# A convolution block on eight cores: three residual terms to ScalarE, two samples' statistics to ScalarE sums, and one transfer for the row factor parts

## The chip, the cores and the metric

The kernel runs on the 8 cores of one Trainium2 chip. Each core takes 8 of the 64 samples and exchanges nothing with the others. The metric is device time in microseconds (us) of the slowest core. The kernel before takes 152.08 us, the median of three runs (151.91 to 152.32). A core has five engines with a queue each: TensorE (PE, matmuls), VectorE (DVE), ScalarE (ACT), GpSimd (POOL), and SyncE (SP), which here only issues DMA transfers. Queues run in order and meet through semaphores.

## The reference

```python
def _gn(v, G=32, eps=1e-5):            # group norm, no affine part
    g = v.reshape(B_, G, C_ // G, H_, W_)
    m = jnp.mean(g, axis=(2, 3, 4), keepdims=True); s = jnp.var(g, axis=(2, 3, 4), keepdims=True)
    return ((g - m) / jnp.sqrt(s + eps)).reshape(v.shape)

def _L0_conv_ref(x, Wa, ba, Wp, bp, temp, denom_bias):
    res = x                                                   # x is (64, 128, 64, 25); 8 heads of 16 channels
    w = jnp.einsum('nctv,oc->notv', x, Wa) + ba[None, :, None, None]
    w = w.reshape(N, H, hd, T, V).transpose(0, 1, 3, 4, 2).reshape(N, H, T * V, hd)
    w_sq = w * w
    denom = jnp.maximum(jnp.cumsum(w_sq, axis=2), 1e-12)
    tmp = jnp.sum(w_sq / denom + denom_bias, axis=-1) * temp
    Pi = jax.nn.softmax(tmp, axis=2)
    dots = jnp.cumsum(w_sq * Pi[..., None], axis=2) / (jnp.cumsum(Pi, axis=2) + 1e-08)[..., None]
    y = -(w * Pi[..., None]) / (1.0 + dots)
    ...
    y = jnp.einsum('nctv,oc->notv', y, Wp) + bp[None, :, None, None] + res
    return jax.nn.relu(y)

x = x + _L0_conv_ref(_gn(x), Wa, ba, Wp, bp, temp, denom_bias)
```

## The kernel before

A sample is one tile of 128 channels (partitions) by 1600 positions. Almost every step works on halves of 800 positions, or on quarters of 400; samples 0 and 7 take some steps in finer pieces. `chunks` gives the cuts of the attention part (quarters for sample 7), `out_chunks` those of the output part (quarters for all).

The steps of one sample n, by their names in the program:
- `stats.n` (VectorE): mean and variance of each channel, four `bn_stats` of 400 positions and one `bn_aggr`. A group of samples g (`STATS`: 0; 1; 2 and 3; 4 and 5; 6 and 7) then goes through `mean.g` (TensorE), `devsq.g` (ScalarE), `var.g` (TensorE), `rstd.g` (ScalarE), `mr.g` (VectorE), `bias.g` (TensorE), `biasw.g` (ScalarE); `scalewa.n` scales the matrix Wa for the sample.
- `wide.n.h` (TensorE, `w_unit`): the first projection of half h, then `sq.n.h` and `cw.n.h` (ScalarE), its square and its copy. The next `wide` may not start before both have read the unit.
- `cum.n.h` (VectorE, running sum), `lnc.n` and `expc.n` (ScalarE, the reciprocal through a logarithm), `ratio.n` (VectorE), `heads.n` (TensorE, sum over a head), then the softmax: `max.n`, `rowmax.n`, `maxh.n`, `ebias.n`, `exph.n`, `sums.n`, `chs.n`, `d.n`, `lnd.n`, `lnu.n`.
- Two factors, e and u, stand in 128 rows of 100 positions and have to be spread to all channels. Each is cut into three bf16 parts (`erest`, `elo`, `urest`, `ulo` on GpSimd). For samples 1 to 6 the parts go to HBM and come back in 96 rows by DMA (`oute`, `stacke`, `outu`, `stacku` on SyncE); `erow` and `urow` (TensorE) spread them. Samples 0 and 7 are spread without DMA.
- `a.n.c` and `scan.n.c` (VectorE), `lng.n.c`, `expg.n.c` (ScalarE), `y.n.c` (GpSimd, one piece on VectorE).
- The output, in quarters, through the two banks of `out_unit`: `resp.n.c` (TensorE) multiplies a scaled identity (`residual[n]`, made by `resid.n` on GpSimd) with x and opens the sum in the bank, `proj.n.c` (TensorE) adds the second projection, and `relu.n.c` (ScalarE, samples 0 to 5) or `final.n.c` (VectorE, samples 6 and 7) empties it. `addx` (GpSimd) and `store` (SyncE) follow.

`fill` is a matmul on zeros whose result nobody reads. The order on each engine is a list of these names in `ORDER`, written out by hand; nothing else sets it. All DMAs of a core are issued by SyncE.

## Time and profile before

| | |
|---|---|
| three runs | 152.08 us median (151.91 to 152.32) |
| the profiled execution | 152.34 us; span of its slowest core 150.8 us |
| spans of the eight cores | 147.6 to 150.8 us |
| busy: PE, DVE, ACT, POOL | 126.7, 121.3, 102.7, 82.2 us |

The span is the time from the first to the last instruction of a core; the other 1.54 us of the profiled execution lie outside it. Busy time counts overlapping instructions of an engine once. The rows of a timeline have a start, a duration, the engine, the line, the operation with its tiles, and in brackets the idle time before it and what ended that; consecutive instructions often overlap by 0.1 us or so, and so the distance between two starts is shorter than a duration.

### The profile page before, as it was taken

The page shows a single profiled execution, that of the slowest core. Times are in us where ns is not written, and L with a number is a line of the kernel's source. Part 1 is how long each engine was busy: PE and PEld are TensorE (multiplying, and loading weights), DVE is VectorE, ACT ScalarE, POOL GpSimd, SP SyncE. Part 2 cuts the span into 40 slices and gives each one's busy share as a digit, 9 for nine tenths or more (in the row PEclk, how much of TensorE's full clock was granted, in tenths as well). Part 3 has the DMA queues.
Part 4 walks back from the last instruction along what each step waited for, and adds up shares of the span by engine and source line. Part 5 has one row for each costly group of instructions (what it writes and reads, how often), then busy time and mean ns, then how long its engine had stood idle before and what let it go on. Part 6 is the DMA issues. An engine that isn't in the chain of part 4 may idle for free.

```text
span 150.8 us, 3441 instructions; the slowest of 8 cores (147.6 to 150.8 us)
## 1 busy us (share of the span) xinstructions
PE 126.7 (84%) x973; PEld 82.8 (55%) x973; DVE 121.3 (80%) x157; ACT 102.7 (68%) x167; POOL 82.2 (54%) x106
## 2 busy tenths in 40 slices
...
GB/s 84 235 311 290 327 357 324 58 7 0 2 0 4 0 41 58 15 17 78 59 29 29 98 53 43 98 74 47 183 128 69 65 208 421 68 215 7 20 406 228
DMA packets 9826, 17.94 MB, mean 119 GB/s; under 512 B 5488, under 2 KB 7536, under 8 KB 9808
## 3 DMA queue, kind: packets, MB, share of 16 engines
...
q8 instruction: 8, 0.13, 0.4%
...
HBM read 9.33 MB, written 8.40 MB: 118 GB/s over the span
## 4 chain that ended last, share of the span: by engine, by line
PE 52%; DVE 16%; issue 14%; ACT 9%; DMA 4%; DVEq 1%; ACTq 0%; SPq 0%
PE w_unit L502 13%; PE out_unit L609 10%; PE out_unit L618 10%; DVE g L927 5%; PE scan_unit L553 5%; DMA x<-in_x 4%; PE scan_unit L542 3%; DVE cum L866 3%; PE out_unit L442 2%; PE head_ps L519 2%; DVE bn L847 2%; ACT g L667 2%; DVE cum L874 2%; ACT cum L682 2%; PE head_ps L442 1%
## 5 line engine op out<-in xcount | busy, mean ns | idle before, releaser
L502 PE MATMUL w_unit<-x,wa_scaled 128*128 128x512 f32 (+1 forms) x64 | 31.9, 631 | 5.3 <-ACT w L673 3.7
L825 POOL TENSOR_TENSOR w<-w,r 128x800 f32<-128x800 f32 (+1 forms) x17 | 31.7, 1867 | 6.7 <-ACT r L722 6.7
L609 PE MATMUL out_unit<-x,residual 128*128 128x400 f32 x64 | 27.4, 514 | 0.0
L618 PE MATMUL out_unit<-w,wp_neg 128*128 128x400 f32 x64 | 26.7, 511 | 0.2 <-POOL w L825 0.2
L502 PEld LDWEIGHTS w_unit<-x,wa_scaled 128*128 128x128 f32 x64 | 13.4, 230 | 17.6 <-issue 17.2
L847 DVE BATCH_NORM_STATS2 bn<-x 128x6 f32<-128x400 f32 x32 | 16.1, 563 | 8.4 <-DMA x<-in_x 8.3
L830 POOL TENSOR_TENSOR w<-w,x 128x800 f32<-128x800 f32 x12 | 22.6, 1884 | 0.1
L714 ACT ACTIVATE scan_unit<-g,s_chan 128x800 f32<-128x800 f32 (+1 forms) x18 | 15.5, 860 | 5.8 <-DVE g L927 5.0
L667 ACT ACTIVATE g<-w_unit,bias_w 128x800 f32<-128x800 f32 x16 | 14.8, 925 | 6.2 <-PE w_unit L502 6.0
L722 ACT ACTIVATE r<-scan_unit 128x800 f32<-128x800 f32 (+1 forms) x18 | 13.8, 766 | 7.5 <-PE scan_unit L553 5.4
L927 DVE TENSOR_TENSOR_SCAN g<-g,spare_ps 128x800 f32<-128x800 f32 (+1 forms) x10 | 16.2, 1623 | 1.0 <-DVE g L917 0.9
L673 ACT ACTIVATE w<-w_unit,bias_w 128x800 f32<-128x800 f32 x16 | 14.9, 930 | 1.8 <-PE w_unit L502 1.8
L741 ACT ACTIVATE w<-out_unit,bias_o 128x400 f32<-128x400 f32 x24 | 14.1, 591 | 2.6 <-PE out_unit L618 2.6
L866 DVE TENSOR_TENSOR_SCAN cum<-g,cum,spare_ps 128x800 f32<-128x800 f32 x8 | 15.0, 1878 | 0.8 <-ACT g L667 0.8
L866 DVE TENSOR_TENSOR_SCAN cum<-g,spare_ps 128x800 f32<-128x800 f32 x8 | 14.5, 1812 | 1.1 <-ACT g L667 1.1
L874 DVE SCALAR_TENSOR_TENSOR cum<-cum,g 128x1600 f32<-128x1600 f32 (+2 forms) x10 | 14.7, 1475 | 0.8 <-ACT cum L682 0.8
L618 PEld LDWEIGHTS out_unit<-w,wp_neg 128*128 128x128 f32 x64 | 11.2, 190 | 6.7 <-issue 0.8
L927 DVE TENSOR_TENSOR_SCAN g<-g,s_chan,spare_ps 128x800 f32<-128x800 f32 (+1 forms) x8 | 14.2, 1773 | 0.5 <-DVE g L917 0.5
L678 ACT ACTIVATE cum<-cum,ln_floor 128x1600 f32<-128x1600 f32 (+2 forms) x10 | 13.7, 1372 | 0.2 <-DVE cum L866 0.2
L609 PEld LDWEIGHTS out_unit<-x,residual 128*128 128x128 f32 x64 | 10.7, 190 | 4.7 <-issue 1.4
L682 ACT ACTIVATE cum<-cum 128x1600 f32<-128x1600 f32 (+2 forms) x10 | 12.7, 1271 | 0.1
L917 DVE SCALAR_TENSOR_TENSOR g<-g,scan_unit 128x800 f32<-128x800 f32 x10 | 9.7, 973 | 1.3 <-PE scan_unit L553 1.2
...
## 6 DMA issues: line engine op xcount, KB each, us to landing
...
stack_e<-bounce SPq DMA_DIRECT2D x6, 150.0 KB, 2.3
...
stack_u<-bounce SPq DMA_DIRECT2D x6, 150.0 KB, 2.4
...
```

Of the source, the lines that this page charges most:

```text
L502: mm = nc.tensor.matmul(w_unit[:, lo:hi], wa_scaled[n][:, :], xt[n][:, h * HALF + lo:h * HALF + hi], start=True, stop=True)
L609: nc.tensor.matmul(z_at(n, c)[:, lo:hi], residual[n][:, :], xt[n][:, at + lo:at + hi], start=True, stop=False, skip_group_check=True)
L618: mm = nc.tensor.matmul(z_at(n, c)[:, lo:hi], wp_neg[:, :], wt[n][:, at + lo:at + hi], start=False, stop=True, skip_group_check=True)
L667: act.activation(half(gt[n], h), w_unit[:, 0:HALF], ACT.Square, bias=bias_w[:, n:n + 1]).then_inc(wsq_done, 1)
L682: act.activation(cut(cum[n], h), cut(cum[n], h), ACT.Exp, scale=-1.0).then_inc(rcum_done, halves(h))
L714: act.activation(in_unit(scan_unit, n, c), by_quarter(gt[n], n, c), ACT.Ln, scale=s_chan[:, n, 0:1]).then_inc(lng_done, 1)
L825: pool.tensor_tensor(chunk(wt[n], n, c), chunk(wt[n], n, c), chunk(rt[n], n, c), ALU.mult).then_inc(y_pool, 1)
L830: pool.tensor_tensor(chunk(wt[n], n, c), chunk(wt[n], n, c), chunk(xt[n], n, c), ALU.add).then_inc(x_added, 1)
L847: piece = dve.bn_stats(bn[:, n, q, :], xt[n][:, q * QUARTER:(q + 1) * QUARTER])
L866: dve.tensor_tensor_scan(half(cum[n], h), half(gt[n], h), unused(HALF) if n in CUM_BESIDE_PSUM else half(gt[n], h), cum[n][:, HALF - 1:HAL ...
L874: dve.scalar_tensor_tensor(out=cut(cum[n], h), in0=cut(cum[n], h), scalar=RATIO_MAX, in1=cut(gt[n], h), op0=ALU.min, op1=ALU.mult).then_in ...
L927: dve.tensor_tensor_scan(gt[n][:, lo:hi], gt[n][:, lo:hi], unused(hi - lo) if n in SCAN_BESIDE_PSUM else gt[n][:, lo:hi], gt[n][:, lo - 1: ...
```

## The change

Three things are changed, and the orders of all five engines are written anew.

1. `RES_ON_PE` shrinks from all samples to 0 to 4. For samples 5 to 7 `resp.n.c` and `resid.n` go, and ScalarE writes rstd·x + bias (for 6 and 7 with 1 + rstd) into the bank of `out_unit` (`res.n.c`, 128x400, from SBUF to PSUM); `proj.n.c` waits for it and adds to it. `relu` and `final` then leave out the bias.
2. `STATS_ON_ACT` holds samples 4 and 6: for them `stats.n` goes from VectorE. ScalarE runs `statsum.n` (sum of x₀ − x over 1600 positions) and `statsq.n` (sum of its square), and GpSimd makes mean and variance out of them in four instructions of one column (`statfin.n`).
3. The three parts of e and of u leave in one transfer in place of three: the buffer in HBM is laid out by partition, and the row of 300 numbers of a partition is one piece. The transfer waits for the last part.

The rest is order. `fill` stood five times at the start of TensorE's list (10 matmuls); now three stand there (`fillh.0.2`, `fill.2.1`, `fills.0.2`, 6 matmuls), none ahead of the first `mean`.

```diff
-RES_ON_PE = [0, 1, 2, 3, 4, 5, 6, 7]
+RES_ON_PE = [0, 1, 2, 3, 4]
+STATS_ON_ACT = [4, 6]
...
-            def e_part_out(n, p):
...
-                sp.dma_start(bounce[0, n % 2, p].rearrange("r j c -> j r c"), parts_e[n % 2][:, p, :]).then_inc(e_out[n], 16)
+            def e_parts_out(n):
+                sp.wait_ge(e_lo_done, n + 1)
+                for i in [i for i in DMA_SAMPLES if i < n and i % 2 == n % 2][-1:]:
+                    sp.wait_ge(e_stacked[i], 16)
+                sp.dma_start(bounce[0, n % 2], parts_e[n % 2][:, :, :]).then_inc(e_out[n], 16)
...
-                pe.wait_ge(mv_done, hi)
+                pe.wait_ge(mv_done, sum(i < hi for i in STATS_ON_DVE))
+                if any(i < hi for i in STATS_ON_ACT):
+                    pe.wait_ge(shift_done, 4 * sum(i < hi for i in STATS_ON_ACT))
...
+            def sum_of_x(n):
+                act.wait_ge(x_loaded[n], 16)
+                act.activation(wt[n][:, :], xt[n][:, :], ACT.Identity, bias=xt[n][:, 0:1], scale=-1.0,
+                               accum_out=shift_sum[:, n:n + 1]).then_inc(sum_done, 1)
+            def sum_of_squares(n):
+                act.wait_ge(sum_done, STATS_ON_ACT.index(n) + 1)
+                act.activation(wt[n][:, :], xt[n][:, :], ACT.Square, bias=xt[n][:, 0:1], scale=-1.0,
+                               accum_out=shift_sq[:, n:n + 1]).then_inc(sq_sum_done, 1)
...
+            def shifted_stats(n):
+                i = STATS_ON_ACT.index(n)
+                pool.wait_ge(sum_done, i + 1)
+                pool.tensor_scalar(shift_mean[:, n:n + 1], shift_sum[:, n:n + 1], 1.0 / TV, 1.0, ALU.mult,
+                                   ALU.mult).then_inc(shift_done, 1)
...
+                pool.wait_ge(sq_sum_done, i + 1)
+                pool.wait_ge(shift_done, 4 * i + 3)
+                pool.tensor_scalar(mean_var[:, n, 1:2], shift_sq[:, n:n + 1], 1.0 / TV, shift_mean[:, n:n + 1], ALU.mult,
+                                   ALU.subtract).then_inc(shift_done, 1)
```

`residual_sum`, which runs `res.n.c`, was there before but had no sample:

```python
def residual_sum(n, c):
    if c == 0:
        act.wait_ge(bias_o_done, group_of(n) + 1)
        act.wait_ge(rstd1_done, group_of(n) + 1)
    ...
    wait_out_unit(act, n, c)
    share = rstd if n in FINAL_ON_ACT else rstd1
    act.activation(z_at(n, c), out_chunk(xt[n], n, c), ACT.Identity, bias=bias_o[:, n:n + 1],
                   scale=share[:, n:n + 1]).then_inc(res_done, 1)
```

TensorE's list at its start, before: `L442` with `zeros` is a fill, L481 and L482 are `var.0`, L502 is `wide.0.0`, the last row is `bias.0`.

```order
L442 MATMUL out_unit<-zeros 128x504 x2
L442 MATMUL spare_ps<-zeros 128x504 x4
L442 MATMUL out_unit<-mean_var,early 128x1 x2
L481 MATMUL out_unit<-mean_var,early 128x1
L482 MATMUL out_unit<-dev_sq,early 128x1
L442 MATMUL out_unit<-zeros 128x504 x2
L502 MATMUL w_unit<-x,wa_scaled 128x512
L502 MATMUL w_unit<-x,wa_scaled 128x288
L442 MATMUL out_unit<-mr,early 128x1
```

The same place after (L431 is the old L442, L493 is `wide`):

```order
L431 MATMUL out_unit<-mean_var,early 128x1 x2
L472 MATMUL out_unit<-mean_var,early 128x1
L473 MATMUL out_unit<-dev_sq,early 128x1
L431 MATMUL out_unit<-mr,early 128x1
L493 MATMUL w_unit<-x,wa_scaled 128x512
L493 MATMUL w_unit<-x,wa_scaled 128x288
```

`bias.0` moved ahead of `wide.0.0`, and the eight fill matmuls around `mean.0` and `var.0` are gone.

ScalarE's list around sample 1's first projection, before: L667 is `sq`, L673 is `cw`, L638 is `devsq.2`, L646 and L648 are `rstd.2`, L682 is the second half of `expc.0`.

```order
L667 ACTIVATE g<-w_unit,bias_w 128x800
L638 ACTIVATE dev_sq<-out_unit 128x2
L673 ACTIVATE w<-w_unit,bias_w 128x800
L646 ACTIVATE lvar<-out_unit,eps_gn 128x2
L648 ACTIVATE rstd<-lvar 128x2
L682 ACTIVATE cum<-cum 128x801
L673 ACTIVATE w<-w_unit,bias_w 128x800
L667 ACTIVATE g<-w_unit,bias_w 128x800
```

The same place after (L669 `sq`, L675 `cw`, L628 `statsum.4`, L633 `statsq.4`, L695 `exph.0`):

```order
L669 ACTIVATE g<-w_unit,bias_w 128x800
L675 ACTIVATE w<-w_unit,bias_w 128x800
L628 ACTIVATE w,shift_sum<-x 128x1600
L640 ACTIVATE dev_sq<-out_unit 128x2
L669 ACTIVATE g<-w_unit,bias_w 128x800
L648 ACTIVATE lvar<-out_unit,eps_gn 128x2
L650 ACTIVATE rstd<-lvar 128x2
L695 ACTIVATE parts_e,esum<-head_ps,ebias 128x100
L633 ACTIVATE w,shift_sq<-x 128x1600
L675 ACTIVATE w<-w_unit,bias_w 128x800
```

Both sums of sample 4 stand between the first `cw` of sample 1 and its second; `exph.0` now comes ahead of `cw.1.1`, and `expc.0` is done before sample 1 begins.

ScalarE's list after the last `relu` of sample 4, before: L741 is `relu`, L693 `exph.7`, L722 `expg`, L714 `lng`, L698 `chs.7`.

```order
L741 ACTIVATE w<-out_unit,bias_o 128x400 x2
L693 ACTIVATE parts_e,esum<-head_ps,ebias 128x100
L722 ACTIVATE r<-scan_unit 128x800
L741 ACTIVATE w<-out_unit,bias_o 128x400
L714 ACTIVATE scan_unit<-g,s_chan 128x2x400
L698 ACTIVATE s_chan<-head_ps 128x2
L741 ACTIVATE w<-out_unit,bias_o 128x400
L722 ACTIVATE r<-scan_unit 128x800
```

The same place after (L743 `relu`, L735 `res`, L724 `expg`, L716 `lng`, L695 `exph.7`):

```order
L743 ACTIVATE w<-out_unit,bias_o 128x400 x2
L735 ACTIVATE out_unit<-x,bias_o,rstd 128x400 x2
L724 ACTIVATE r<-scan_unit 128x800
L743 ACTIVATE w<-out_unit 128x400
L716 ACTIVATE scan_unit<-g,s_chan 128x2x400
L743 ACTIVATE w<-out_unit 128x400
L735 ACTIVATE out_unit<-x,bias_o,rstd 128x400
L695 ACTIVATE parts_e,esum<-head_ps,ebias 128x100
L724 ACTIVATE r<-scan_unit 128x800
```

Four quarters of residual term per sample stand between the `relu`, `lng` and `expg` of the last three samples, each behind whatever the list has before it.

## Rows read from the trace of the kernel before

**Rows 1.** The page: busy time, share and count by engine.

```profile
PE 126.7 (84%) x973; PEld 82.8 (55%) x973; DVE 121.3 (80%) x157; ACT 102.7 (68%) x167; POOL 82.2 (54%) x106
```

**Rows 2.** Windows, slowest core: stretch, length, busy by engine, granted clock, DMA share, GB/s.

```profile
0.00:60.00 60.00, 45.41 (x280) 30.80 (x281) 45.51 (x73) 35.34 (x60) 16.07 (x42) 0.91 0.43 131
60.00:112.00 52.00, 48.40 (x424) 30.74 (x420) 50.31 (x54) 49.39 (x77) 38.76 (x44) 1.00 0.26 68
112.00:146.00 34.00, 32.87 (x275) 21.23 (x274) 25.47 (x32) 17.98 (x32) 27.34 (x22) 1.00 0.41 154
```

**Rows 3.** Timeline of VectorE, the stats of sample 3.

```profile
19.92 2.01 DVE L847 BATCH_NORM_STATS2 bn<-x 128x6 f32<-128x400 f32 x4
22.03 0.26 DVE L850 BATCH_NORM_AGGREGATE mean_var<-bn 128x2 f32<-128x24 f32 x1
```

**Rows 4.** Groups by form: count, busy us, mean ns, idle before.

```profile
L609 PE MATMUL out_unit<-x,residual 128*128 128x400 f32 x64 | 27.4, 514 | 0.0
...
L682 ACT ACTIVATE cum<-cum 128x1600 f32<-128x1600 f32 x6 | 9.2, 1533 | 0.1
...
L714 ACT ACTIVATE scan_unit<-g,s_chan 128x400 f32<-128x400 f32 x4 | 2.4, 596 | 3.1 <-DVE g L927 3.1
...
L693 ACT ACTIVATION_READ_ACCUMULATOR parts_e<-head_ps,ebias 128x1 f32 x8 | 1.6, 200 | 0.0
```

**Rows 5.** Waits of VectorE from 112 to 146: releaser, total, times, longest.

```profile
DVE w L943 <- PE out_unit L618: 2.1, 3, 0.8
DVE g L917 <- PE w_unit L542: 1.9, 2, 1.1
DVE parts_u L909 <- ACT D L702: 1.7, 1, 1.7
```

**Rows 6.** Waits of ScalarE from 28 to 60.

```profile
ACT g L667 <- PE w_unit L502: 3.7, 4, 1.8
ACT w L673 <- PE w_unit L502: 1.8, 2, 1.3
```

**Rows 7.** Timeline of ScalarE: rstd.0, and the last instruction.

```profile
11.82 0.20 ACT L648 ACTIVATE rstd<-lvar 128x1 f32<-128x1 f32 x1
...
142.59 0.50 ACT L722 ACTIVATE r<-scan_unit 128x400 f32<-128x400 f32 x1 [1.31 <-PE scan_unit L553]
```

**Rows 8.** Timeline of VectorE: last scan and last final.

```profile
139.12 1.05 DVE L927 TENSOR_TENSOR_SCAN g<-g,spare_ps 128x400 f32<-128x400 f32 x1 [0.17 <-DVE g L917]
...
144.68 1.31 DVE L943 SCALAR_TENSOR_TENSOR w<-out_unit,bias_o,x 128x400 f32<-128x400 f32 x2 [0.84 <-PE out_unit L618]
```

**Rows 9.** Timeline of TensorE: projections early, and a fill.

```profile
24.07 3.00 PE L502 MATMUL w_unit<-x,wa_scaled 128*128 128x512 f32 x4 [2.06 <-ACT w L673]
...
27.57 0.60 PE L442 MATMUL out_unit<-zeros 128*128 128x504 bf16 x2
...
29.12 1.58 PE L502 MATMUL w_unit<-x,wa_scaled 128*128 128x512 f32 x4 [0.24 <-ACT w L673]
...
40.80 2.52 PE L502 MATMUL w_unit<-x,wa_scaled 128*128 128x512 f32 x4
```

**Rows 10.** The chain that ended last: start, duration, engine, line.

```profile
122.28 0.74 PE out_unit L609 x2
123.02 0.67 PE out_unit L618 x2
```

**Rows 11.** Timeline of GpSimd: the same small instruction twice.

```profile
65.11 0.19 POOL L774 TENSOR_SCALAR minus_ebias<-ebias 128x1 f32<-128x1 f32 x1 [0.33 <-DVE ebias L889]
...
75.77 1.62 POOL L774 TENSOR_SCALAR minus_ebias<-ebias 128x1 f32<-128x1 f32 x1 [1.51 <-DVE ebias L889]
```

**Rows 12.** Spans and mean granted clock of cores.

```profile
core 1: 150.8 us, clock 0.965
...
core 4: 148.6 us, clock 0.991
```

**Rows 13.** Waits of SyncE.

```profile
SPq L394 <- DMA bounce<-parts_e: 10.0, 5, 2.9
```

More of the change, by code:

```diff
@@ L51 @@
     "PE": """
-        fill.2.1 fill.2 fill.2 mean.0 var.0 fill.2.1 wide.0.0 bias.0 mean.1 var.1 wide.0.1 bias.1 wide.1.0
-        mean.2 fill.2.1 var.2 wide.1.1 bias.2 heads.0 wide.2.0 mean.3 rowmax.0 wide.2.1 var.3 sums.0 bias.3
-        wide.3.0 erow.0.0 heads.1 wide.3.1 erow.0.1 rowmax.1 mean.4 var.4 wide.4.0 sums.1 urow.0.0 bias.4
-        wide.4.1 urow.0.1 heads.2 wide.5.0 erow.1.0 rowmax.2 resp.0.0 proj.0.0 resp.0.1 erow.1.1 wide.5.1
-        sums.2 proj.0.1 resp.0.2 heads.3 urow.1.0 proj.0.2 rowmax.3 wide.6.0 resp.0.3 urow.1.1 sums.3
@@ L62 @@
-        proj.4.1 rowmax.7 urow.5.0 resp.4.2 resp.4.3 proj.4.2 proj.4.3 urow.5.1 erow.6.0 resp.5.0 proj.5.0
-        sums.7 resp.5.1 erow.6.1 proj.5.1 resp.5.2 urow.6.0 proj.5.2 resp.5.3 proj.5.3 resp.6.0 urow.6.1
-        erow.7.0 resp.6.1 proj.6.0 proj.6.1 erow.7.1 erow.7.2 resp.6.2 proj.6.2 urow.7.0 resp.6.3 proj.6.3
-        erow.7.3 urow.7.1 resp.7.0 urow.7.2 proj.7.0 resp.7.1 proj.7.1 urow.7.3 resp.7.2 resp.7.3 proj.7.2
-        proj.7.3
+        mean.0 var.0 bias.0 wide.0.0 mean.1 fillh.0.2 var.1 wide.0.1 wide.1.0 bias.1 fill.2.1 mean.2 heads.0
@@ new lines @@
+        wide.1.1 rowmax.0 var.2 fills.0.2 sums.0 erow.0.0 bias.2 wide.2.0 mean.3 erow.0.1 wide.2.1 var.3
+        heads.1 rowmax.1 wide.3.0 bias.3 sums.1 urow.0.0 wide.3.1 mean.4 urow.0.1 var.4 heads.2 erow.1.0
+        bias.4 rowmax.2 wide.4.0 erow.1.1 sums.2 resp.0.0 proj.0.0 resp.0.1 proj.0.1 urow.1.0 resp.0.2
+        wide.4.1 heads.3 urow.1.1 proj.0.2 rowmax.3 erow.2.0 resp.1.0 wide.5.0 erow.2.1 resp.0.3 sums.3
+        proj.0.3 proj.1.0 wide.5.1 urow.2.0 heads.4 resp.1.1 rowmax.4 proj.1.1 urow.2.1 wide.6.0 erow.3.0
@@ L67 @@
+        urow.6.0 proj.5.2 sums.7 proj.5.3 urow.6.1 erow.7.0 erow.7.1 proj.6.0 erow.7.2 proj.6.1 erow.7.3
+        urow.7.0 proj.6.2 urow.7.1 proj.6.3 urow.7.2 proj.7.0 proj.7.1 urow.7.3 proj.7.2 proj.7.3
     """,
     "ACT": """
[L69 to L71 removed]
@@ L77 @@
[L77 to L80 removed]
+        devsq.0 rstd.0 scalewa.0 biasw.0 sq.0.0 devsq.1 cw.0.0 rstd.1 scalewa.1 lnc.0.0 sq.0.1 cw.0.1
```

136 lines of the change are left out of this document (64 added, 72 removed).

## The prediction

> **What bounds the kernel now.** I read the page first, then windows over three stretches, then the waits of each engine in them, then timelines at the places where the change acts. On the page TensorE is busy 126.7 us, VectorE 121.3, ScalarE 102.7 [rows 1]. Such averages hide the stages. From 60 to 112 us three engines are nearly full together: VectorE 50.31 of 52 us, ScalarE 49.39, TensorE 48.40 [rows 2]. From 112 to 146 TensorE alone is full, 32.87 of 34, with VectorE at 25.47 and ScalarE at 17.98 [rows 2]. In the first 60 us nobody is full: VectorE has 45.51, ScalarE 35.34. So VectorE leads up to about 112 us, and then TensorE works off what it owes of the output part. The reader should see that order: a relief of VectorE counts early, a relief of TensorE counts late.
>
> The last stretch also shows what cannot go. The last scan of sample 7 ends at 139.12 + 1.05 = 140.17, the last `final` at 144.68 + 1.31 = 145.99 [rows 8]; those 5.8 us are the drain (lng, urow, expg, y, proj, final of one quarter), and the store follows to 150.8. The change touches neither.
>
> **The statistics.** `stats` of one sample costs VectorE 2.01 + 0.26 = 2.27 us [rows 3]; two go, 4.5 us. Both stood in the first 60 us, ahead of the stretch in which VectorE is full, and everything behind them on VectorE moves up; I count all of it: -4.5. What is late next is ScalarE. It gets four instructions of 1600 columns with an accumulator. No such instruction stands in the trace; the nearest rows are an Exp of 1600 columns, 1.53 us, and the accumulator's read, 0.20 [rows 4]: 4 x 1.73 = 6.9 us. Per sample that is 3.5 us of ScalarE for 2.27 of VectorE. From 28 to 60 us ScalarE waited 3.7 + 1.8 = 5.5 us for the first projection [rows 6], and the new list puts the four sums exactly there, between `sq` and `cw` of samples 1 to 3. Queued behind a sum are the `cw` that frees `w_unit` for the next `wide`, and `lnc` for VectorE's `ratio`. At best 5.5 of the 6.9 hide and 1.4 stay, at worst all 6.9 stay, since from 60 to 112 ScalarE has only 2.6 us free. A gap is rarely met exactly; I take three quarters of the 5.5 as used: 6.9 - 4.1 = 2.8 us lost.
>
> GpSimd's eight one-column instructions: the nearest row is 0.19 us, once 1.62 us for the same form [rows 11], so 1.5 to 13 us in all; three `resid` go. GpSimd is busy 16.07 of the first 60 us [rows 2], and nobody needs the statistics of 4 to 7 before `mean.3` and `mean.4`. I take 0. Without that cover each stall of 1.62 would delay `elo` or `y`.
>
> **The residual terms.** Twelve `resp` go from TensorE, all from the last stretch. In the chain that ended last one takes 0.74 us when it follows other work and its `proj` 0.67 [rows 10]; over all 64 matmuls the mean of one is 0.514 with overlap [rows 4]. With 0.70 for a pair: 12 x 0.70 = 8.4 us off an engine that had 32.87 of 34. TensorE then needs 24.5 there, less than VectorE's 25.47, and so the 8.4 cannot all be had. What can be had is what VectorE waited for TensorE's queue: 2.1 (`final` for `proj`), 1.9 (`a` for `erow`, which stood behind `resp` and `proj`) and 1.7 (`lnu.7` for `lnd.7`, which stands in ScalarE's list behind `relu`s that wait for `proj`), together 5.7 us [rows 5]. Part of it is dependency and stays; the 1.9 falls on samples 5 and 6, where `resp` of sample 4 is still on TensorE. I take 3.5 of 5.7: -3.5. Bounds 0 and -5.7.
>
> ScalarE gets twelve `res` of 400 columns, SBUF to PSUM; the same shape and direction is 0.596 us [rows 4], 7.2 us in sum. It had 16 us free from 112 to 146 and keeps 8.8; cost 0 on the path, if it is never held where it shouldn't be (a rival below). The handover is longer: `proj` now waits for another engine. Two quarters in flight need res 0.6, proj 0.67, relu 0.6 and three handovers of some 0.15 (the idle of 0.17 before a dependent scan [rows 8]), 2.3 us a bank, 1.15 us a quarter; TensorE's resp and proj took 1.41. So no loss there.
>
> **The order at the start.** `mr.0` and `bias.0` come ahead of `stats.1` and `wide.0.0`. rstd.0 ends at 12.02 [rows 7], and so `sq.0.0` can't begin much sooner than before; the loads of x still pace VectorE. `expc.0` no longer waits behind sample 1's projection, which lets `heads.0` run some us sooner, but that head start only pays if VectorE has less idle time in total. I take 0, bounds -1.5 and +1. Eight of ten fill matmuls stood in idle time of TensorE at the start; I take 0 for them, the other end is a rival.
>
> **One transfer for three parts.** SyncE waited 10.0 us for parts to land, five times, 2.9 at most [rows 13], but among the waits of TensorE there is none on a transfer. The first two parts now leave only with the third, which was the one that was waited for. 24 issues fewer. I take 0; bounded by the 2.9 us wait, once, and by -1.
>
> **Sum.** 150.8 - 4.5 - 3.5 + 2.8 = 145.6 us of span. 1.54 us lie outside the span, so 147.1 against the profiled 152.34; the median of the runs is 0.26 lower than that execution: 146.9 us.
>
> **Rivals.** First, both reliefs pay in full: 5.5 hidden of ScalarE's sums and all 5.7 of VectorE's waits gone. 150.8 - 4.5 - 5.7 + 1.4 = 142.0, or 143.3 us. For it speaks that the new lists interleave the three full engines anew; against it that no stretch of the old trace has two engines above 97%.
>
> Second, ScalarE becomes the bound to 112 us. It had 35.34 + 49.39 = 84.7 us of work by then against VectorE's 95.8; after the change 91.6 against 91.3, and ScalarE has hardly begun when `rstd.0` ends at 12.02 [rows 7]. Then VectorE's 4.5 bring nothing, and ScalarE's 1.4 that find no gap come on top: 150.8 + 1.4 - 3.5 = 148.7, or 150.0 us. The Trainium skill (ScalarE: Activation LUTs, Rules for kernel authors) tells one to use VectorE and not ScalarE for adds and multiplies. This rival is that rule for this kernel, and the trace agrees on the price, 3.5 us against 2.27 a sample.
>
> Third, slower than before: ScalarE is held in the last stretch. `res.6.2` to `res.7.3` are six quarters that may write a bank only after a `final` on VectorE, and that stands there behind a scan of 1.05 us [rows 8] and is itself some 0.6 long. While ScalarE stands at such a `res`, the `lng` and `expg` of sample 7 behind it wait, and they are in the drain. Full price 1.65 a quarter; I take 1.3: 145.6 + 7.8 = 153.4, or 154.7 us. It decides from 0.9 us a quarter (5.2 us in all). For it: six of the twelve depend on VectorE. Against it: ScalarE had 16 us free there.
>
> Fourth, the clock. TensorE's first projections took 3.00 us and the one after the fill at 27.57 took 1.58; at 40.80 one took 2.52 again, and the granted clock of the first 60 us is 0.91 [rows 2, 9]. Before it rose TensorE had worked 3.00 us in one piece. With fills gone and `wide.2.0` behind ScalarE's sums, four more projections could run at 3.00: 4 x 1.42 = 5.7 us, 151.3, or 152.6; with a third of it hidden 150.7 us. The Trainium skill (TensorE: Matmul & The Clock Gate, Part 1) holds that the throttled clock is the default and that activity releases it, which is why the removal of fills speaks against the change. In the other direction, core 4, at clock 0.991, needed 148.6 us against 150.8 of core 1 at 0.965 [rows 12]: up to 2.2 us are the clock's, either way, and lie in my own range.
>
> **How the numbers follow.** Forecast 0.60 (own range 144.5 to 149.3), both in full 0.10, ScalarE bound 0.13, held ScalarE 0.11, clock 0.06. The range that leaves out no more than 2 in 10 reaches from 143.5 (into the first rival) to 151.4 (over the second and most of the fourth). 0.3%, about what can be told from no change, is 0.46 us. Faster: 0.60 + 0.10 + 0.11 + 0.02 = 0.83; the same 0.04 (edges of the second and fourth); slower 0.13.
>
> **What would show it.** Right: VectorE's busy time near 116.8, TensorE's near 117 to 118, ScalarE's near 115; VectorE still above 95% in the middle; the wait of `lnu.7` and those of `final` shorter. ScalarE bound: VectorE waits in the middle for `lnc`, `expc` or `sq`, over 4 us in sum. Held ScalarE: waits of `res` for `final` in the last 20 us of 0.9 each. Clock: projections of 3.00 us beyond 30 us. Wrong altogether: TensorE waiting for stacked factors, which I count at nothing.

## The result: 5% slower, and the profile after

The changed kernel takes 159.56 us, the median of four runs (158.82 to 160.56), against 152.00 for the kernel before beside it: 1.050 times as long, interval 1.046 to 1.054. The prediction was 146.9 us and faster. It has the wrong sign, and the time lies outside the range. In some executions the cores of one half of the chip run at a lower clock and end some per cent later; the ratios and, unless something else is said, the mean spans leave these out.

The page of the changed kernel: busy time by engine; the granted clock in 40 slices; GB/s in the same slices (one slice is 3.9 us); the chain that ended last, by line.

```profile
PE 119.8 (76%) x945; PEld 79.4 (50%) x945; DVE 120.7 (77%) x147; ACT 114.6 (73%) x187; POOL 79.6 (51%) x111
...
PEclk9999999567799999999999999999999955879999
...
GB/s 99 254 302 280 347 330 274 16 4 4 0 0 0 45 39 50 71 41 43 74 45 39 75 43 43 0 85 76 37 415 302 212 73 208 2 2 4 0 344 282
...
DMA x<-in_x 9%; PE out_unit L609 7%; PE w_unit L493 6%; DMA bounce<-parts_e 5%; DVE cum L885 5%; PE out_unit L600 4%; PE head_ps L510 4%; DVE g L946 3%; PE scan_unit L544 2%; PE scan_unit L533 2%; ACT cum L680 2%; PE head_ps L513 2%; ACT cu
```

Against [rows 1], TensorE's busy time fell by 6.9 us and ScalarE's rose by 11.9, both about as forecast. VectorE's fell by 0.6 only, and on six other cores it is 121.9 us or more. A transfer, `bounce<-parts_e`, has 5% of the chain. And the clock is low in a place where it had been full: the 33rd to 36th slice, 126 to 142 us. In the 8th to 11th slice it is low too, and there two projections ran long, one of them this row of TensorE (a `wide` takes 1.58 us at the full clock):

```profile
38.48 2.79 PE L493 MATMUL w_unit<-x,wa_scaled 128*128 128x512 f32 x4
```

In before the long ones beyond 30 us took 2.37 to 2.52. The fourth rival had named 3.00 as its sign, and this comes near it.

Windows of the slowest core of after, as in [rows 2]: stretch, length, busy of PE, PEld, DVE, ACT, POOL, granted clock, DMA share, GB/s.

```profile
0.00:60.00 60.00, 39.39 (x303) 27.70 (x304) 41.67 (x61) 38.45 (x66) 14.03 (x39) 0.91 0.42 131
60.00:112.00 52.00, 48.90 (x394) 31.14 (x393) 49.95 (x52) 48.71 (x73) 38.21 (x50) 1.00 0.20 52
112.00:146.00 34.00, 27.12 (x223) 18.08 (x220) 24.52 (x29) 23.01 (x44) 23.22 (x21) 0.85 0.44 145
```

The middle is as full as before. The loss starts at 112 us: no engine there is over 80%, so they wait for something in turn. The waits name it (releaser; total us, times, longest):

```profile
ACT w L743 <- PE out_unit L609: 7.5, 2, 6.7
...
DVE g L936 <- PE w_unit L533: 5.0, 2, 4.0
...
PE w_unit L533 <- DMA stack_e<-bounce: 4.4, 1, 4.4
```

Read from the bottom: TensorE waits for a transfer, VectorE's `a` for TensorE, and ScalarE's `relu.5.0` for a `proj` queued behind. SyncE's timeline (start, duration of the issue, line, transfer, count) shows where the transfer stood:

```profile
113.04 2.40 SPq L414 DMA_DIRECT2D out<-w  x3
115.67 1.09 SPq L385 DMA_DIRECT2D bounce<-parts_e  x1
117.45 0.66 SPq L414 DMA_DIRECT2D out<-w  x1
123.70 0.33 SPq L391 DMA_DIRECT2D stack_e<-bounce  x1
```

`oute.6`, 150 KB, is issued at 115.67, and SyncE can issue `stacke.6`, which waits for its landing, only at 123.70. TensorE in the meantime:

```profile
121.67 0.52 PE L533 MATMUL scan_unit<-stack_u,sel 96*128 96x100 bf16 x8 [0.42 <-ACT scan_unit L716]
126.60 0.83 PE L533 MATMUL w_unit<-stack_e,sel 96*128 96x100 bf16 x8 [4.41 <-DMA stack_e<-bounce]
127.35 1.56 PE L510 MATMUL head_ps<-cum,headw 128*32 128x100 f32 x32
```

The five other `oute` land in about 2.5 us, this one in 7.9. What differs is the row above it: three stores of 800 KB, 2.4 MB. At the 415 GB/s of that slice they need 5.8 us. They had begun 2.6 us before `oute.6`, so this estimate gives 5.8 + 2.5 - 2.6 = 5.7 us and leaves 2.2 of the 7.9 over; the next slice moved only 302 GB/s, and a fourth store was issued at 117.45. How the rest divides is not shown. And from 126.60 on TensorE works at the low clock: `heads.7`, the last row, takes 1.56 us where it takes 0.89 at the full one.

### The profile page after: what moved, and what is told of

Read it like the earlier page. It is cut to its first block, busy times and chain, and to the rows that moved or that the text cites. A ratio compares the mean times of both kernels' runs of the same rounds, so it can differ in the third digit from the quotient of the medians.

```text
span 157.3 us, 3365 instructions; the slowest of 8 cores (155.9 to 157.3 us)
## 1 busy us (share of the span) xinstructions
PE 119.8 (76%) x945; PEld 79.4 (50%) x945; DVE 120.7 (77%) x147; ACT 114.6 (73%) x187; POOL 79.6 (51%) x111
## 4 chain that ended last, share of the span: by engine, by line
PE 32%; DMA 16%; DVE 16%; issue 14%; ACT 11%; SPq 3%; POOL 3%; POOLq 1%; DVEq 1%; ACTq 0%
DMA x<-in_x 9%; PE out_unit L609 7%; PE w_unit L493 6%; DMA bounce<-parts_e 5%; DVE cum L885 5%; PE out_unit L600 4%; PE head_ps L510 4%; DVE g L946 3%; PE scan_unit L544 2%; PE scan_unit L533 2%; ACT cum L680 2%; PE head_ps L513 2%; ACT cum L684 2%; DMA stack_e<-bounce 2%; SPq L378 2%
## 5 line engine op out<-in xcount | busy, mean ns | idle before, releaser
L493 PE MATMUL w_unit<-x,wa_scaled 128*128 128x512 f32 (+1 forms) x64 | 30.4, 605 | 3.5 <-ACT w L675 2.5
L843 POOL TENSOR_TENSOR w<-w,r 128x800 f32<-128x800 f32 (+1 forms) x17 | 29.7, 1752 | 5.8 <-ACT r L724 5.8
L609 PE MATMUL out_unit<-w,wp_neg 128*128 128x400 f32 x64 | 29.2, 552 | 2.0 <-ACT out_unit L735 1.1
L848 POOL TENSOR_TENSOR w<-w,x 128x800 f32<-128x800 f32 x12 | 23.4, 1946 | 3.3 <-ACT w L743 3.3
L493 PEld LDWEIGHTS w_unit<-x,wa_scaled 128*128 128x128 f32 x64 | 13.3, 225 | 16.4 <-issue 15.7
L669 ACT ACTIVATE g<-w_unit,bias_w 128x800 f32<-128x800 f32 x16 | 14.8, 927 | 6.9 <-PE w_unit L493 6.7
L716 ACT ACTIVATE scan_unit<-g,s_chan 128x800 f32<-128x800 f32 (+1 forms) x18 | 15.5, 862 | 3.2 <-DVE g L946 2.6
L600 PE MATMUL out_unit<-x,residual 128*128 128x400 f32 x40 | 17.2, 515 | 0.2 <-ACT w L743 0.2
L893 DVE SCALAR_TENSOR_TENSOR cum<-cum,g 128x1600 f32<-128x1600 f32 (+2 forms) x10 | 16.4, 1652 | 1.2 <-ACT cum L684 1.2
L866 DVE BATCH_NORM_STATS2 bn<-x 128x6 f32<-128x400 f32 x24 | 12.1, 562 | 6.9 <-DMA x<-in_x 6.9
L675 ACT ACTIVATE w<-w_unit,bias_w 128x800 f32<-128x800 f32 x16 | 14.7, 922 | 0.1
L724 ACT ACTIVATE r<-scan_unit 128x800 f32<-128x800 f32 (+1 forms) x18 | 13.7, 760 | 0.6 <-PE scan_unit L544 0.5
L833 POOL TENSOR_TENSOR parts_u<-parts_u 128x100 f32<-128x100 f32 x8 | 4.3, 533 | 18.2 <-DVE parts_u L928 18.2
L743 ACT ACTIVATE w<-out_unit,bias_o 128x400 f32<-128x400 f32 x20 | 11.8, 595 | 0.1
L936 DVE SCALAR_TENSOR_TENSOR g<-g,w_unit 128x800 f32<-128x800 f32 (+1 forms) x8 | 6.1, 772 | 5.9 <-PE w_unit L533 5.0
```

What stands on the lines that cost most here:

```text
L493: mm = nc.tensor.matmul(w_unit[:, lo:hi], wa_scaled[n][:, :], xt[n][:, h * HALF + lo:h * HALF + hi], start=True, stop=True)
L600: nc.tensor.matmul(z_at(n, c)[:, lo:hi], residual[n][:, :], xt[n][:, at + lo:at + hi], start=True, stop=False, skip_group_check=True)
L609: mm = nc.tensor.matmul(z_at(n, c)[:, lo:hi], wp_neg[:, :], wt[n][:, at + lo:at + hi], start=False, stop=True, skip_group_check=True)
L669: act.activation(half(gt[n], h), w_unit[:, 0:HALF], ACT.Square, bias=bias_w[:, n:n + 1]).then_inc(wsq_done, 1)
L716: act.activation(in_unit(scan_unit, n, c), by_quarter(gt[n], n, c), ACT.Ln, scale=s_chan[:, n, 0:1]).then_inc(lng_done, 1)
L843: pool.tensor_tensor(chunk(wt[n], n, c), chunk(wt[n], n, c), chunk(rt[n], n, c), ALU.mult).then_inc(y_pool, 1)
```

## The experiments

The comparison of steps goes by two numbers: the ratio to the kernel before on the same chip, and the mean span over all cores, which was 149.1 us for before and 155.7 for after.

### The stores ahead of the factor parts

First theory: the stores ahead of `oute.6` hold it. Rival: merging the parts makes the transfer late.

```diff
 # e1, on after, SyncE's list
-... stacku.5 store.0 store.1 store.2 oute.6 store.3 stacke.6 outu.6 stacku.6 store.4
+... stacku.5 oute.6 stacke.6 outu.6 stacku.6 store.0 store.1 store.2 store.3 store.4
 # e2, on before: the parts merged, nothing else
-    oute.n.0 oute.n.1 oute.n.2   (outu likewise)
+    oute.n
 # e8, on e2: the stores ahead
-... oute.5 store.0 stacke.5 outu.5 oute.6 stacke.6 stacku.5 outu.6 stacku.6 store.1 store.2 ...
+... oute.5 stacke.5 outu.5 store.0 store.1 store.2 oute.6 stacke.6 stacku.5 outu.6 stacku.6 ...
```

> The changed kernel with one thing moved: the stores of samples 0 to 3 stand on SyncE behind the last factor transfer of sample 6 and no longer around it. Theory A (the transfer of sample 6's e parts takes 7.9 us because 2.4 MB of output were issued just ahead of it): that transfer takes 2.5 us again, TensorE's wait of 4.4 us and VectorE's of 4.0 at 122 to 127 us go, and with them the clock's fall behind them; 159.6 goes to about 151 (149 to 153). Rival B (ScalarE's residual terms are held behind each other in the last stretch): ScalarE still waits 5 us and more for out_unit, and the time stays at 157 or above. Rival C (the middle stretch lost what the end was to gain): between the two, 153 to 156.

> The kernel before with one part of the change alone: the three parts of e and u leave in one transfer, at the place in SyncE's list where the third part stood. All other orders, the residual terms and the statistics are those of before. All theories: no wait on a transfer appears on TensorE, 152 us within 0.5. If one transfer of 150 KB is by itself slower on the path, 153 or more.

> The kernel before with the one transfer, and with the stores of samples 0, 1 and 2 directly ahead of sample 6's e parts on SyncE, as in the changed kernel; all other lists of before. If 2.4 MB of output ahead of a small transfer hold it up, that transfer takes 6 to 8 us in place of 2.5, TensorE waits 2 to 5 us for stack_e at about 121 to 126 us, and the time is 155 (153.5 to 157). If the 7.9 us of the changed kernel had another cause, 152.2 within 0.5.

e1: 156.89 us, 1.034 (1.024 to 1.043), mean span 152.7: 3.1 us off the 155.7, and the wait for `stack_e` is gone from TensorE's list. The fall to about 151 us that was expected did not come, and the low clock behind the wait stayed: 0.73 to 0.96 from 124 to 134 us on seven of eight cores. e2: 1.0007 (0.996 to 1.005): merging as such costs nothing. e8: 158.42 us, 1.044 (1.038 to 1.049). On before's own code the three stores ahead of `oute.6` cost 6.3 us:

```profile
106.70 2.46 SPq L414 DMA_DIRECT2D out<-w  x3
109.32 1.16 SPq L385 DMA_DIRECT2D bounce<-parts_e  x1
116.85 0.33 SPq L391 DMA_DIRECT2D stack_e<-bounce  x1
```

The transfer lands after 7.4 us here too. But TensorE's long wait is another one:

```profile
PE scan_unit L533 <- DMA stack_u<-bounce: 5.1, 1, 5.1
```

In this list `stacku.5` stands behind `stacke.6`, which waits for the late `oute.6`, and so sample 5's other factor is late as well; in the changed kernel `stacku.5` was issued ahead of the stores. So both runs show that stores ahead of `oute.6` make it late and that this costs time. The 6.3 us are the price in before's list, and not the price in the changed one. The Trainium skill (DMA: Bandwidth & Descriptors, Queues, rings and completion order) states that on each DMA engine the descriptors of one issuing engine are consumed in ring order; the 7.9 and 7.4 us against 2.5 agree with it. What e1 leaves is 3.6 us of mean span more than before.

### Residual terms alone, statistics alone

```diff
 # e3, on before: res.5 to res.7 on ScalarE
-RES_ON_PE = [0, 1, 2, 3, 4, 5, 6, 7]
+RES_ON_PE = [0, 1, 2, 3, 4]
 # e4, on e2: statsum and statsq of 4 behind sq.1.1, of 6 behind expc.1;
 #     mean.3 later, behind wide.2.1, and devsq.3 later, behind sq.2.1
+STATS_ON_ACT = [4, 6]
 # e5, on e3, ScalarE's list: lnd.7 behind relu.5.2, two places earlier
```

> The kernel before with the residual terms of samples 5 to 7 on ScalarE alone, put into the old order of ScalarE behind the relu or scan that frees their bank. By the prediction's term the end comes 3.5 us sooner: 148.5 (147 to 150.5). Rival B (ScalarE is held): 153 to 157, with waits of ScalarE for out_unit of more than 5 us in sum in the last 25 us.

> The kernel before with the statistics of samples 4 and 6 as ScalarE sums (and the one transfer of e2, which e2 prices): the four sums stand behind the second square of sample 1 and behind the exponential of sample 1's sum. By the prediction's terms: VectorE 4.5 less, ScalarE 2.8 more, 150.3 (148.5 to 152). Rival C (ScalarE becomes the bound in the first 112 us): 153 to 155, with VectorE's waits for ScalarE longer by 3 us and more.

> The residual terms on ScalarE alone once more, but with the logarithm lnd.7 two places earlier in ScalarE's list, ahead of res.6.0. In the first run of this part VectorE waited 3.6 us for it. If order alone cost what that run lost, 2 to 2.7 us come back and the time is 153 (152.3 to 153.8). If TensorE's clock in the last 25 us is what costs (it fell there on every core, on none before), the time stays near 155 or falls by less than 1 us.

Both edits lose when put into before's order. e3: 155.68 us, 1.028 (1.022 to 1.034). e4: 157.25, 1.036 (1.027 to 1.045). Waits of TensorE in e3:

```profile
PE out_unit L617 <- ACT out_unit L732: 4.0, 4, 1.5
...
PE scan_unit L541 <- ACT scan_unit L713: 3.2, 3, 1.9
```

and of VectorE and TensorE in e4:

```profile
DVE D L917 <- ACT s_chan L700: 6.5, 2, 5.7
PE w_unit L493 <- ACT w L675: 6.1, 4, 3.6
```

In both, others now stand for ScalarE. In e3 `proj` waits for `res`. In e4 a chain forms, which begins with this row of TensorE:

```profile
36.88 3.00 PE L493 MATMUL w_unit<-x,wa_scaled 128*128 128x512 f32 x4 [3.55 <-ACT w L675]
```

ScalarE's two sums of sample 4 run from 31.16 to 34.69 us, `cw.2.0` comes behind them, and `wide.2.1` waits 3.55 us for it and then takes 3.00 us at the low clock instead of 1.58. `mean.3`, `var.3` and `sums.0` stand behind it in TensorE's list, so `chs.0` comes at 43.47 and VectorE's `d.0` has waited 5.7 us. e4 had also moved `mean.3` and `devsq.3`, and what that adds is not separated. `res.n.c` measured 0.67 to 0.69 us (predicted 0.596), a sum 1.63 and its read 0.20 (predicted 1.53 and 0.20). So the sizes were near; the price depends on where the list puts them. e5: 155.28, 1.022 (1.016 to 1.028): the place of `lnd.7` is worth 0.4 us in the median and 0.8 in mean span, not 2 to 2.7.

### The clock

```diff
 # e6, on before, TensorE's list: every fill out
 # e7, on e1: 8 fills around mean.0 and var.0, fill.6.1 behind wide.1.0, fills.0.4 for fills.0.2
 # e9, on e7, TensorE's list
-erow.6.0 heads.7 ... rowmax.7 urow.6.0 proj.5.2 sums.7 proj.5.3
+erow.6.0 fillh.7.4 heads.7 ... rowmax.7 fillw.2 urow.6.0 fillw.2 proj.5.2 sums.7 fillw.2 proj.5.3
+    def fill_scan_unit(k):
+        pe.wait_ge(a_done, count(6, 1))
+        for _ in range(k):
+            one(w_unit[:, FILL_AT:BANK], zeros[:, 0:C], zeros[:, FILL_AT:])
 # e11, on e9: 2 to 6 fills also ahead of wide.1.0, sums.0, erow.0.0, wide.2.1, rowmax.1, bias.3, urow.0.0, wide.3.1
```

> The kernel before with its five fill entries (ten matmuls on zeros) taken out of TensorE's list and nothing else changed. The prediction counted them at 0: 152.2 within 0.5. If they hold TensorE's clock up, some more cores show a granted clock under 0.85 between 20 and 60 us and the time is 153.5 to 155.

> The first run of this study (the changed kernel with the stores of samples 0 to 3 behind the factors) with fills put back: the eight of before around mean.0 and var.0, six in the gap of 2 us behind wide.1.0, four in place of two ahead of sums.0. If the clock between 20 and 60 us (0.74 to 0.91 there, 0.80 to 1.00 before) costs, it rises to 0.9 and more and the time falls from 156 to 153.5 (152.5 to 155). If it doesn't matter, 156 within 0.7.

> The kernel after with its stores behind the parts' transfers and with idle matmuls early, and now four idle matmuls (504 columns of zeros each) ahead of heads.7 and two each ahead of urow.6.0, proj.5.2 and proj.5.3, where TensorE idled for 1.1, 0.57, 0.47 and 0.41 us on the cores whose clock then fell. If the clock of the last stretch falls because of those pauses: granted clock of 0.95 or more after 120 us on all eight cores, and 148 to 150 us in all. If it falls for a cause that these pauses do not touch (the clock of the cores is then as before, 0.85 to 0.90 there on most of them): 155 to 156 us.

> The kernel after with late stores and the idle matmuls of the last stretch, and now idle matmuls also ahead of eight waits of the first 60 us (3 to 6 ahead of wide.1.0, wide.2.1 and wide.3.1, 2 elsewhere), where the slowest core's clock was 0.66 to 0.83 between 40 and 60 us. If what is left against the kernel before is this early clock on single cores: 0.95 or more from 20 to 60 us on all cores, the slowest core near the fastest one of the run without them (147 to 149), 149 to 151 us in all. If idle matmuls cannot hold it there, or ScalarE's and VectorE's own queues set that stretch: 153 to 155 us as without them.

e6: 1.005 (1.002 to 1.009), so before's fills are worth 0.7 us. e7: 155.70 us (expected 153.5). e7 and e9 have no ratio and are read by the mean span over all their executions, 151.3 for e7, and by single cores. Core 6 of e7 ended after 146.7 us, core 5 after 153.8. Their windows, core 6 first:

```profile
124.00:134.00 10.00, 8.48 (x91) 5.75 (x88) 7.98 (x12) 8.48 (x17) 7.51 (x9) 1.00 0.59 239
```

```profile
124.00:134.00 10.00, 7.45 (x66) 4.53 (x67) 8.22 (x9) 7.25 (x15) 8.96 (x7) 0.88 0.98 348
134.00:154.00 20.00, 13.25 (x121) 9.03 (x119) 11.12 (x18) 10.29 (x19) 9.31 (x8) 0.84 0.41 164
```

From 124 to 134 us six of e7's cores have 0.74 to 0.89, and the two with 1.00 are the two that end first. Ahead of the fall TensorE of core 5 paused four times, for 1.11, 0.57, 0.47 and 0.41 us, in the stretch where `resp` of sample 5 had stood before. The longest is ahead of `heads.7`:

```profile
124.98 0.89 PE L511 MATMUL head_ps<-cum,headw 128*32 128x100 f32 x32 [1.11 <-DVE cum L894]
```

It waits for VectorE's `ratio.7`, which is twice as long here as before (below); the other three wait for ScalarE's `lng` and `res`. With fills in those pauses (e9), a core as late as that one, core 0, kept the full clock:

```profile
124.00:134.00 10.00, 9.02 (x88) 4.97 (x85) 8.46 (x8) 7.54 (x15) 9.14 (x8) 1.00 0.83 297
134.00:150.00 16.00, 11.49 (x121) 7.57 (x120) 11.24 (x19) 10.75 (x20) 9.78 (x9) 1.00 0.49 197
```

All eight cores were at 1.00 from 124 to 134 us; mean span over all executions 149.7, 1.6 less than e7. So the fall in that stretch belongs to the pauses. The median of e9, 154.36 us, misses the expected 148 to 150, and from 134 to 150 us six cores still have 0.88 to 0.96. e11 adds more early fills: over all executions 149.2, 0.5 less than e9; mean span by the rule of the other runs 148.4, ratio 0.996 (0.992 to 1.001), level with before. The median of all its executions was 153.03 against 152.13. Here the changed kernel has come back to where it began, and the predicted gain is still missing.

### The two edits taken back in the mended order

```diff
 # e10, on e7: RES_ON_PE all; resp.5 to resp.7 back on TensorE, each some places ahead of its proj
 # e12, on e5: parts merged; 20 fills ahead of urow.6.1, proj.5.2, proj.6.1, proj.6.3, proj.7.0, urow.7.3, proj.7.2
 # e14, on e13 (below): STATS_ON_ACT empty, stats.4 ahead of stats.5, stats.6 ahead of stats.7
```

> The same late stores and early idle matmuls, without those of the last stretch, but with the residual products of samples 5 to 7 back on TensorE (twelve more steps of about 0.5 us there, twelve sums fewer on ScalarE); the statistics of 4 and 6 stay ScalarE's. If taking the products off TensorE is what leaves it idle enough for its clock to fall: granted clock near 1.0 after 120 us on nearly all cores and 149 to 151.5 us, so the statistics by themselves gain 1 to 3 us. If the fall belongs to the order of the early part or to the statistics on ScalarE: 154 to 156 us with the clock still under 0.9 at the end.

> Before's order with the parts in one transfer and the residual sums of 5 to 7 on ScalarE, statistics all on VectorE, and idle matmuls ahead of seven waits after 120 us (the kernel without them took 155.3). If the residual sums lose only because TensorE's clock falls in the pauses that they leave: granted clock 0.97 or more after 120 us and 150 to 151.5 us, level with before or a little faster. If they lose because TensorE and VectorE wait for ScalarE's sums (4.0 and 4.4 us of waits in the run without idle matmuls): 153.5 to 155.5 us even at the full clock.

> The same kernel with the statistics of samples 4 and 6 back on VectorE (stats.4 ahead of stats.5, stats.6 ahead of stats.7; ScalarE's four passes of 1.6 us and GpSimd's two steps gone). If the path runs through VectorE in the first 60 us: 3 to 4.5 us longer on the cores at full clock, VectorE busy 123 us. If ScalarE's queue sets that stretch: within 1 us of the kernel with the sums on ScalarE, or shorter.

e10: 159.74 us, 1.044 (1.037 to 1.051), mean span 155.1 against 151.3 of e7, although its clock was high at the end; expected were 149 to 151.5. A window of e10, core 5:

```profile
125.00:150.00 25.00, 21.28 (x167) 13.11 (x165) 15.37 (x21) 10.59 (x20) 16.54 (x15) 1.00 0.56 209
```

TensorE is the busiest engine there again. In this order, with my placing of the twelve, taking the residual terms back costs 3.8 us, near the step's 3.5. e12: 155.33, 1.021 (1.015 to 1.026), no better than e5 although its clock from 112 to 150 us was 0.94 to 1.00, against 0.91 to 0.98 in e5. Its six cores with the full clock from 124 to 134 us still end after 150.5 us in the mean, 1.4 more than before's. So in before's order the late clock alone is not what made them lose. Its early clock, 0.80 to 0.92 from 20 to 60 us, may have a part, and so may the waits for ScalarE; no run took these away by themselves.

e14: 159.70, 1.050 (1.046 to 1.054), mean span 155.7 against 149.0 and 148.6 of e13 and e15. The statistics of two samples on VectorE cost 6.7 us or more there, above the 3 to 4.5 of the theory, and the opposite of the rival. VectorE was busy 125.6 us, where 123 were expected and e15 has 120.0; the clock of the stretch from 60 to 112 us was 0.94, which takes part of it.

These figures are not the worth of the edits by themselves. An edit put into before's order loses 3.4 or 5 us (e3, e4), and an edit taken out of the new order loses 3.8 or 6.7 (e10, e14); each time the rest of the order stayed as it was written for the other case, and no run separates that from the edit. What the four do show is that the new order needs both edits. It had them in e11 and was only level with before, so the places at which something else in it costs time were still to be found.

### VectorE and GpSimd taking turns

VectorE's busy time should have dropped by 4.5. The groups of `ebias` (8 instructions of one column) stood at 2.9 us, mean 358 ns, before, and in e11:

```profile
L916 DVE SCALAR_TENSOR_TENSOR ebias<-top,c_row 128x1 f32<-128x1 f32 x8 | 5.4, 671 | 1.0 <-DVE top L910 0.3
```

The rows of VectorE in after (`ebias.6`; both halves of `ratio.7`, which took 1.87 us together before):

```profile
112.36 1.49 DVE L908 SCALAR_TENSOR_TENSOR ebias<-top,c_row 128x1 f32<-128x1 f32 x1
...
119.97 3.56 DVE L893 SCALAR_TENSOR_TENSOR cum<-cum,g 128x799 f32<-128x799 f32 x2
```

and of GpSimd beside them:

```profile
111.95 1.88 POOL L848 TENSOR_TENSOR w<-w,x 128x800 f32<-128x800 f32 x1
...
120.54 2.13 POOL L843 TENSOR_TENSOR w<-w,r 128x800 f32<-128x800 f32 x1 [0.51 <-ACT r L724]
122.64 2.61 POOL L848 TENSOR_TENSOR w<-w,x 128x800 f32<-128x800 f32 x1
```

`ebias.6` has one column and alone takes 0.22 us. It starts at 112.36 and ends at 113.85, where GpSimd's product, begun at 111.95, has just ended (113.83). With `ratio.7` the two go in turn: the first half from 119.97 (about 0.95 us), GpSimd's product behind it until 122.67, the second half behind that until 123.53, GpSimd's next behind that. All of these instructions read two tensors in SBUF. The scans, which read `spare_ps` in PSUM, keep their 1.88 us beside the same GpSimd products. The 1.62 us in [rows 11], which I had left as a stray, is the same thing from GpSimd's side: before's `ratio` ran from 75.52 to 77.34. The Trainium skill (SBUF — State Buffer, Who interferes with whom) states that a VectorE instruction with two SBUF inputs contends with a GpSimd instruction that reads SBUF, that the lock on their shared ports is exclusive, and that the order of issue decides who blocks. The trace agrees, with 1.49 against 0.22 us where GpSimd came first, and with 2.13 and 2.61 against 1.88 for GpSimd's products where VectorE did.

```diff
 # e13, e15 (the same kernel), on e11, VectorE's list
-... scan.5.1 ratio.7.0 ratio.7.1 a.6.0
+... scan.5.1 ratio.7 a.6.0
 # e17, on e15; e18, on e16: the maximum goes to a free column of head_ps
-        top = sb("top", [C, N])
+        top_ps = head_ps[:, CHAN_AT + 6:CHAN_AT + 6 + N]
-                dve.reduce_max(top[:, n:n + 1], row_ps, axis=AX.X)
+                dve.reduce_max(top_ps[:, n:n + 1], row_ps, axis=AX.X)
-                dve.scalar_tensor_tensor(out=ebias[:, n:n + 1], in0=top[:, n:n + 1], scalar=c_row[:, :],
+                dve.scalar_tensor_tensor(out=ebias[:, n:n + 1], in0=top_ps[:, n:n + 1], scalar=c_row[:, :],
 # e16, on before, TensorE's list: 18 fills ahead of wide.1.0, heads.0, wide.2.1, bias.3, wide.3.1, var.4
```

> The kernel with late stores and all idle matmuls, and with ratio.7 as one VectorE instruction of 1600 columns instead of two of 799 and 801. In the run without this, a product of two SBUF tensors by VectorE and one by GpSimd never ran at once: each started when the other ended (ratio.7.1 behind y.5.1, and y.5.1 behind ratio.7.0), 3.56 us for the two halves against 1.87 before. If it is this taking of turns: ratio.7 takes 1.8 us, the addx behind it 1.88 us (2.64 before), VectorE is busy 119.1 us (120.8 before), and the cores at full clock end 1 to 1.8 us earlier, 146 to 147. If the two halves are long for a cause of their own (their size, the state of the buffers): one piece of 3.5 us and no change.

> The kernel with ratio.7 in one piece once more, unchanged, for a profile of an execution like its other ones (in the profiled one of the first time every fp32 matmul took 1.16 us instead of 0.52). The other eleven executions took 151.5 to 157.8 us, no less than with ratio.7 in halves, so the shorter instruction bought nothing at the end: if the 1.7 us were taken from VectorE, its busy time is 119.1 and they must show as longer waits of VectorE behind it (for heads.7, the sums of it and ScalarE's ln); if another product of two SBUF tensors has come to stand beside GpSimd instead, busy is 120.8 as before.

> The kernel before, with nothing of the change, and 18 more idle matmuls of 504 columns ahead of six steps of the first 60 us (wide.1.0, heads.0, wide.2.1, bias.3, wide.3.1, var.4), in front of which TensorE idled 0.2 to 2.1 us. Before's slowest cores (150.8 us) had a granted clock of 0.74 between 40 and 60 us, its cores at full clock there took 148.5. If that low clock is what makes them slowest: clock 0.95 or more there on all cores and 149.5 to 151 us, faster than both kernels. If the early clock costs nothing there: 152 to 153.

> The kernel with ratio.7 whole, late stores and all idle matmuls, and now with the maximum of the heads (top, one column a sample) written to a free column of head_ps, so that ebias reads one SBUF tensor and one in PSUM instead of two in SBUF. Its eight instructions of one column took 0.22 us four times and 0.9 to 1.75 us where a GpSimd product was under way, always until that product's end (6.0 us in all, 2.8 before). If two SBUF inputs are what makes VectorE wait for GpSimd: eight times 0.2 to 0.3 us, VectorE's busy time down by 3.5 to 4 us to 116 (which is what the prediction had), and 0.5 to 2 us off the whole, 149.5 to 151. If any VectorE instruction with an SBUF input waits: 6.0 us as before and no change.

> The kernel before with early idle matmuls and the same column in PSUM. There only ebias.7 stood behind a GpSimd product (1.32 us against 0.22), in a stretch in which TensorE is the busiest engine: 0 to 1 us off, 150 to 151.

e13: 152.80 us, 1.001 (0.998 to 1.004). e15, the same kernel: 151.29, 0.997 (0.993 to 1.000). Against e11's 0.996 that is no gain, where 1 to 1.8 us had been expected, though `ratio.7` took 1.80 us as forecast. VectorE's rows in e15 say why:

```profile
115.06 1.80 DVE L901 SCALAR_TENSOR_TENSOR cum<-cum,g 128x1600 f32<-128x1600 f32 x1
117.93 0.99 DVE L944 SCALAR_TENSOR_TENSOR g<-g,w_unit 128x800 f32<-128x800 f32 x1 [1.06 <-PE w_unit L541]
...
122.42 1.75 DVE L916 SCALAR_TENSOR_TENSOR ebias<-top,c_row 128x1 f32<-128x1 f32 x1
```

1.06 us of the 1.76 became a wait for `erow.6.0`, and `ebias.7` met a GpSimd product earlier in its course and stood 1.75 us where it had stood 1.14 in e11. The turn was only moved.

e17 takes the cause away: 148.65 us (146.96 to 149.47), 0.973 (0.967 to 0.978), mean span 144.8. It beats both kernels. Its page and the group of `ebias`:

```profile
PE 123.0 (84%) x994; PEld 78.1 (53%) x994; DVE 116.3 (79%) x146; ACT 114.3 (78%) x187; POOL 79.6 (54%) x111
...
L916 DVE SCALAR_TENSOR_TENSOR ebias<-head_ps,c_row 128x1 f32<-128x1 f32 x8 | 1.7, 216 | 1.0 <-DVE head_ps L910 0.3
```

The eight take 0.22 us in the mean, and VectorE is busy 116.3 us, against 120.0 in e15; the prediction had 116.8. The gain of 3.7 us in the mean span is more than the 0.5 to 2 us expected: `ebias` stands on the way to `exph`, `d` and the factor parts, so its wait was a wait of the whole softmax path. That this path carried it is argued from the order, not tested. The fills play no part in the step, as e15 and e17 share them.

e16: 151.07 us, 0.993 (0.989 to 0.996). Before's own clock had 1 us to give: its core 1 had a granted clock of 0.74 from 40 to 60 us, and now:

```profile
40.00:60.00 20.00, 18.82 (x217) 13.92 (x216) 18.70 (x24) 17.39 (x27) 8.30 (x14) 0.93 0.09 22
```

e18: 151.16, 0.993 (0.989 to 0.996), the same as e16. In before's order the column in PSUM brings nothing, because there `ebias` stood behind GpSimd once at most. So what the three edits with their order are worth over a kernel before that has early fills and the column too is e17 against e18, 0.973 against 0.993: 2%, 2.5 us in the medians and 3.2 in mean span. It is far less than the 3.8 and 6.7 us of e10 and e14 together.

## Why the prediction was wrong, step by step

- **One transfer, taken as 0: the step that failed.** The merging itself was 0 (e2). I counted the 24 issues that went and did not follow what SyncE's new list puts ahead of `oute.6`: `store.0` to `store.2`, 2.4 MB. The transfer took 7.9 us instead of 2.5, and e1 and e8 show that the stores ahead of it made it so. "Wrong altogether: TensorE waiting for stacked factors, which I count at nothing" is what happened, 4.4 us. Taking it back is worth 3.1 us here; putting the stores ahead in before's kernel costs 6.3, by a second late transfer. It is one of three missing costs. My bounds, -1 to 2.9, came from transfers with no more than one store near them in the queue [rows 13].
- **The statistics, -4.5: the instructions went, the time did not.** `bn_stats` fell from 16.1 to 12.1 us, but VectorE's busy time from 121.3 to 120.7 only. `ebias` and `ratio.7` waited for GpSimd's products, 3.2 us more than before on this core and up to 5.1 on others. Of the missing costs this is a larger one than the transfer, 3.7 us of mean span (e15 to e17). Without those waits the 116.8 is met (116.3 in e17). "I count all of it" lacked the question of which instruction comes to stand beside which on GpSimd; [rows 11] held the hint.
- **ScalarE's sums, +2.8.** The durations were near, 7.3 us against 6.9. The loss on the path was not bounded by 1.4 to 6.9: inserted in before's order they cost so much that the edit lost 5 us in all (e4), while in the order written for them taking the edit out loses 6.7 (e14). That is a matter of what is queued behind, as the step said, not of the gaps' sum that it counted.
- **The residual terms, -3.5.** Near in the new order (3.8, e10, with the fit of the order in it), a loss of 3.4 us alone in the old one (e3). What I missed is the other side of a relieved TensorE: with pauses in that stretch its clock was 0.74 to 0.89 from 124 to 134 us on six cores of e7. In e3 it was 0.66 to 0.84 there on five cores, and in before 1.00 on all, so this comes with the edit in the old order too. My clock rival looked only at the first 60 us. Holding the clock there gave 1.6 us.
- **`res` at 0 on the path.** The third rival, ScalarE held by `final`, did not come. Busy time of ScalarE was 114.6 against "near 115", TensorE's 119.8 against 117 to 118.
- **Fills, 0.** Early fills are worth 0.7 us in before as it was and 1.0 more when added (e16). In the changed one the eight that had gone, with eight more, gave 1.4 us of mean span (e1 to e7), and the further ones of e11 0.5. So the fourth rival was there in part, at a third of its 5.7 us.
- **The sum.** With the stores late, the clock held and the turns gone, the profiled span is 146.6 us against the 145.6 of the sum. That is near, but in part by luck: the terms that were added do not have the sizes that e3, e4, e10 and e14 measured, and e17 has more fills than before had. In mean spans the way is 155.7, then 152.7 (stores), 151.3 and 148.4 (fills), 144.8 (turns with GpSimd). The sum left out three costs. The late transfer and the turns lie in the new order; the late fall of the clock comes with the residual terms, and in part with the turn that `ratio.7` takes. Its bounds could not have held them, since each was a cost of something that had been put at nothing.

Open stays which wait alone makes the residual terms lose in before's order (e12), how much of e14's 6.7 us is its lower clock, what either edit is worth with an order written for it alone, and why `ebias` gave 3.7 us and not 2.
